# Gated sums, sixteen top-k rounds and batch 0's convolution woven into one line

### Which function is being tuned?

```python
# end of the first expert layer, 2 of 8 experts per row
g = a * sigmoid(b)
out = out + (einsum('bth,dh->btd', g, Wo) + bo) * comb[..., e:e + 1]
# second attention, 4 heads, 77 keys, the 32 best scores of each row
topv, topi = top_k(scores, 32)
attn = zeros_like(scores).at[bi, hi, ti, topi].set(softmax(topv))
c_t = einsum('btg,bgd->btd', attn.mean(axis=1), V)
x = layernorm(x_text) * (1 + mod_gate * scale_in) + mod_gate * shift_in
y = irfft(rfft(x, n=2 * L) * Kf)[:, :L] + x * D_skip
y = y * (1 + mod_gate * scale_out) + mod_gate * shift_out
xt = x_text + y
xt = xt + gelu(layernorm(xt) @ W1 + b1) @ W2 + b2
# then the last layer norm, and the last expert stage
```

### What does the change do?

One line of 16 slots replaces the stages. Before it, six tiles' sums (LEAD) are finished; slot n holds the four top-k rounds of tile n, and between its rounds the sum of tile n + 8 and the addition of tile n + 6. Kernel spectra and, in slots 9 to 15, batch 0's convolution up to the first feed-forward norms are hung between the rounds. Half of the gated sum and the norms move to ScalarE; the head mask and sum move to ScalarE and GpSimd (an exponential of what was left over is subtracted), and GpSimd adds b2. The gated loads are half as large, and the product of spectra works on two frequency groups at a time. The barrier goes. Batch 1's spectra follow the first feed-forward block. TensorE's orders outside this, and the computation, stay. The diff, cut to its core; most removed lines are left out, as the kernel before is above:

```diff
+LEAD = 6
...
                 def load_gated(i):
                     for k in range(NSEL):
-                        rowsb = scr_g[(k * NT + 4 * i) * P:(k * NT + 4 * i + 4) * P, :]
-                        load(sp, yg[i][:, k, :, :], rowsb.rearrange("(t p) n -> p t n", p=P), f"gy{i % 2}")
+                        rowsb = scr_g[(k * NT + 2 * i) * P:(k * NT + 2 * i + 2) * P, :]
+                        load(sp, yg[i][:, k, :, :], rowsb.rearrange("(t p) n -> p t n", p=P), f"gy{i % 4}")
...
                 load_gated(2)
...
                 load_gated(3)
                 sp.wait_ge(s["k_out"], 64)
                 load(sp, KL, scr_k.rearrange("(k p) n -> p k n", p=P), "k_in")
                 load(sp, DF, d["c_dftf"].rearrange("(k p) n -> p k n", p=P), "dft_in")
+                for i in (4, 5):
+                    sp.wait_ge(s[f"gy{i - 4}"], 32)
+                    load_gated(i)
+                sp.wait_ge(s["gy3"], 32)
+                load_gated(7)
+                sp.wait_ge(s["gy2"], 32)
+                sp.wait_ge(s["sum_ready"], 8)
+                load_gated(6)
...
+                for n in range(NT):
+                    if n + 1 < NT:
+                        scores(n + 1)
+                    if n + LEAD + 1 < NT:
+                        turn_sum(n + LEAD + 1)
+                    if n + LEAD < NT:
+                        out_B(n + LEAD)
+                    if 1 <= n <= 8:
+                        kernel_spectrum(n - 1)
+                    if n:
+                        turn_attn(n - 1)
+                    if n + 2 < NT:
+                        turn_u(n + 2)
+                    if n:
+                        film_in(n - 1)
+                    if n == 9:
+                        spectra(0, 0)
+                    elif n == 10:
+                        spectra(0, 1)
+                    elif n == 12:
+                        inverse(0, 0)
+                    elif n == 13:
+                        inverse(0, 1)
+                    elif n == 14:
+                        b1_folded()
+                        film_pair(0)
+                        film_pair(1)
+                    elif n == 15:
+                        film_pair(2)
+                        film_pair(3)
+                turn_E(0)
+                for f in range(HID1 // P):
+                    hidden(0, f)
+                    if f == 3:
+                        turn_attn(NT - 1)
+                    if f == 6:
+                        film_in(NT - 1)
+                pe.wait_ge(s["AT_sb"], NT)
+                turn_E(1)
+                for n in range(4):
+                    out_E(n)
+                pe.wait_ge(s["xTE_sb"], 4)
+                pe.wait_ge(s["film_sb"], NT)
+                spectra(1, 0)
+                for f in range(HID1 // P):
+                    hidden(1, f)
...
+                def half_sum(T):
+                    i = T // 2
+                    a.wait_ge(s[f"gy{i % 4}"], 32 * (i // 4 + 1))
+                    if T >= 2:
+                        a.wait_ge(s["sumT_ps"], T - 1)
+                    a.activation(G[:, T % 2, :], yg[i][:, 0, T % 2, :], ACT.Copy, scale=cw[:, 0, T:T + 1])\
...
+                def exp_top_and_rest(n):
+                    a.wait_ge(s["top_full"], n + 1)
+                    for h in range(H1):
+                        ins = a.activation(topx[:, n % 2, h, :], top[:, n % 2, h, :], ACT.Exp, bias=smC[:, n % 2, 3, h:h + 1],
+                                           accum_out=smC[:, n % 2, 0, h:h + 1])
+                    ins.then_inc(s["ex_sum"], 1)
+                    for h in range(H1):
+                        R_ = Rk[:, n % 2, h * S2:(h + 1) * S2]
+                        ins = a.activation(R_, R_, ACT.Exp, bias=smC[:, n % 2, 3, h:h + 1])
+                    ins.then_inc(s["rest_exp"], 1)
+                def put_attn(n):
...
+                half_sum(0)
+                half_sum(1)
+                for T in range(LEAD + 1):
+                    put_sumT(T)
+                    half_sum(T + 2)
+                    if T == LEAD - 1:
+                        norm_u(0)
                 put_uT(0)
...
+                for n in range(NT):
                     if n:
...
+                        half_sum(n + LEAD + 3)
+                    if 1 <= n <= 8:
+                        put_kernel(n - 1)
+                    if groups_of_four(n):
+                        norm_u(groups_of_four(n))
+                    if n:
+                        put_attn(n - 1)
+                    if n + 2 < NT:
+                        put_uT(n + 2)
+                    if n:
+                        put_film(n - 1)
+                    if n == 10:
+                        put_spectra(0, 0)
+                    elif n == 11:
+                        put_spectra(0, 1)
+                    elif n == 13:
+                        put_H(0)
+                    elif n == 14:
+                        scale_w1()
+                norm_E(0)
+                exp_top_and_rest(NT - 1)
                 put_xT(0)
...
+                for f in range(HID1 // P):
+                    gelu(0, f)
+                    if f == 3:
+                        put_attn(NT - 1)
+                        norm_E(1)
+                    if f == 6:
+                        put_film(NT - 1)
+                put_xT(1)
+                put_spectra(1, 0)
+                for f in range(HID1 // P):
+                    gelu(1, f)
...
+                def weights(n):
+                    q_, E = smC[:, n % 2], Ex[:, n % 2, :]
+                    p.wait_ge(s["ex_sum"], n + 1)
+                    own.done(p.tensor_tensor(q_[:, 1, :], q_[:, 0, :], negone[:], ALU.pow))
+                    own.settle()
+                    own.done(p.tensor_scalar(q_[:, 2, :], q_[:, 1, :], tmask[:, n:n + 1], None, ALU.mult))
+                    p.wait_ge(s["rest_exp"], n + 1)
+                    own.done(p.tensor_tensor(E, E, Rk[:, n % 2, :], ALU.subtract))
+                    own.settle()
+                    hE = E.rearrange("p (h k) -> p h k", h=H1)
+                    own.done(p.tensor_tensor(hE, hE, q_[:, 2, :].unsqueeze(2).broadcast_to([P, H1, S2]), ALU.mult))
+                    own.settle()
+                    own.done(p.tensor_tensor(E[:, 0:2 * S2], E[:, 0:2 * S2], E[:, 2 * S2:SW], ALU.add))
+                    own.settle()
+                    if n >= 2:
+                        p.wait_ge(s["AT_ps"], n - 1)
+                    p.tensor_tensor(a77[:, n % 2, :], E[:, 0:S2], E[:, S2:2 * S2], ALU.add).then_inc(s["attn_ready"], 1)
...
+                def x_in(n):
+                    p.wait_ge(s["film_sb"], n + 1)
+                    F_, o = filmS[:, n % 2, :], XIN[:, n - n % 4 + XSLOT[n % 4], :]
+                    own.done(p.tensor_tensor(F_[:, 0:D], F_[:, 0:D], U[:, n, :], ALU.mult))
+                    own.settle()
+                    p.tensor_tensor(o, F_[:, 0:D], F_[:, D:2 * D], ALU.add).then_inc(s["xin_ready"], 1)
...
+                for n in range(NT + 2):
+                    if groups_of_four(n):
+                        rstd_u(groups_of_four(n))
+                    if n >= 2:
+                        x_in(n - 2)
+                    if 1 <= n <= NT:
+                        weights(n - 1)
+                    if TB <= n < NT:
+                        for T in (2 * (n - TB), 2 * (n - TB) + 1):
...
                 def sum_gated(T):
-                    i, t = T // 4, T % 4
-                    v.wait_ge(s[f"gy{i % 2}"], 32 * (i // 2 + 1))
-                    if T >= 2:
-                        v.wait_ge(s["sumT_ps"], T - 1)
-                    ts(G[:, T % 2, :], yg[i][:, 0, t, :], cw[:, 0, T:T + 1], None, ALU.mult)
-                    own.settle()
-                    stt(G[:, T % 2, :], yg[i][:, 1, t, :], cw[:, 1, T:T + 1], G[:, T % 2, :], ALU.mult, ALU.add)\
+                    i = T // 2
+                    v.wait_ge(s["half_ready"], T + 1)
+                    v.wait_ge(s[f"gy{i % 4}"], 32 * (i // 4 + 1))
+                    stt(G[:, T % 2, :], yg[i][:, 1, T % 2, :], cw[:, 1, T:T + 1], G[:, T % 2, :], ALU.mult, ALU.add)\
                         .then_inc(s["sum_ready"], 1)
...
+                def add_B(T):
+                    v.wait_ge(s["oB_ps"], T + 1)
+                    v.tensor_tensor(X[:, T, :], X[:, T, :], ps[:, 4, 0:D], ALU.add).then_inc(s["xB_done"], 1)
...
+                def product(b, pair, r):
+                    ms = slice(2 * pair, 2 * pair + 2)
+                    Y, Z = YF[b][:, ms, r::2, :], YF[b][:, ms, 2 + r, :]
+                    xr, xi = XS[b][:, :, 0], XS[b][:, :, 1]
+                    both_j = lambda k: k.unsqueeze(2).broadcast_to([P, k.shape[1], 2, D])
+                    sign = (ALU.subtract, ALU.add)[r]
+                    k0a, k0b = ((KS0r, KS0i), (KS0i, KS0r))[r]
+                    kca, kcb = ((KSCr, KSCi), (KSCi, KSCr))[r]
+                    t4, u = tmpD[:, 0:4 * D].rearrange("p (m j n) -> p m j n", m=2, j=2), \
...
+                    own.settle()
+                    if r == 0:
```

(229 more changed lines are left out.)

794 lines of the change are left out of this document (265 added, 529 removed).

### What does the profiler show before the change?

The page is one execution under the profiler, slowest core; times in us unless marked ns, Lnnn a source line. Parts: engine busy times, 40 slices in busy tenths (PEclk is TensorE's granted clock), DMA queues, the critical chain, the costliest instruction groups (busy, mean ns, idle before and its releaser), DMA issues.

```text
span 828.6 us, 10713 instructions
## 1 busy us (share of the span) xinstructions
PE 674.3 (81%) x3380; PEld 378.4 (46%) x3380; DVE 571.2 (69%) x1711; ACT 302.2 (36%) x654; POOL 358.2 (43%) x386
## 2 busy tenths in 40 slices
PE   4798888539899999995897768776996999899971
PEld 2335544514354545453485333332542564657651
DVE  4879885566984848432688799998865695735266
ACT  2465554303637474621123435545211311031110
POOL 4665442036887878741110567777200120212020
PEclk9989998659999999997899689878895999999996
DMA  8930011201221212122980000300100000000003
GB/s 229 387 81 1 1 42 51 76 27 57 77 95 59 98 59 96 59 89 84 309 305 1 0 1 2 102 2 0 51 1 0 1 0 1 1 0 1 1 0 101
DMA packets 33087, 52.78 MB, mean 64 GB/s; under 512 B 8718, under 2 KB 21582, under 8 KB 32776
## 3 DMA queue, kind: packets, MB, share of 16 engines
q1 hardware_dynamic: 28040, 36.76, 13.4%
q0 software_dynamic: 4992, 15.34, 5.5%
HBM read 36.62 MB, written 15.47 MB: 63 GB/s over the span
## 4 chain that ended last, share of the span: by engine, by line
PE 43%; DVE 35%; ACT 8%; issue 6%; POOL 3%; DMA 2%; POOLq 1%; SPq 0%; DVEq 0%; ACTq 0%
PE ps L467 40%; DVE arena L1508 5%; DVE arena L2004 4%; DVE arena L2001 3%; DVE arena L1625 2%; DVE arena L1621 2%; DVE arena L1611 2%; DVE arena L333 2%; DVE kp L1508 2%; ACT arena L1070 2%; ACT arena L986 1%; ACT L1143 1%; DVE arena L1860 1%; DVE arena L1514 1%; DVE arena L1511 1%
## 5 line engine op out<-in xcount | busy, mean ns | idle before, releaser
L467 PE MATMUL ps<-arena 64*32 64x32 f32 (+10 forms) x2344 | 491.6, 398 | 24.2 <-DVE arena L1797 8.7
L467 PEld LDWEIGHTS ps<-arena 64*32 64x32 f32 (+7 forms) x2344 | 231.5, 153 | 215.3 <-issue 165.6
L986 ACT ACTIVATE arena<-ps 128x512 f32<-128x512 f32 (+4 forms) x252 | 120.9, 492 | 269.8 <-PE ps L467 133.1
L328 POOL TENSOR_SCALAR rstd<-mv 128x1 f32<-128x1 f32 (+2 forms) x30 | 13.7, 457 | 236.0 <-DVE mv L322 183.5
L1860 DVE TENSOR_TENSOR arena<-ps,arena 128x512 f32<-128x512 f32 x39 | 26.9, 689 | 76.8 <-ACT arena L1143 76.3
L1389 POOL DMA_INDIRECT scr_g<-arena,destU x39 | 48.8, 1250 | 35.9 <-DVE arena L1860 26.8
L1347 POOL TENSOR_TENSOR arena<-arena 128x616 f32<-128x616 f32 x32 | 38.9, 1216 | 50.6 <-DVE arena L1613 50.5
L1380 POOL DMA_INDIRECT arena<-scr_z,idsU x39 | 49.5, 1270 | 23.1 <-PE ps L703 11.6
L2004 DVE MATCH_REPLACE8 arena<-arena 128x77 f32<-128x77 f32 x256 | 54.0, 221 | 0.0
L1143 ACT ACTIVATE arena<-ps 128x512 f32<-128x512 f32 x39 | 23.3, 598 | 83.3 <-PE ps L467 83.2
L1281 ACT ACTIVATE arena<-ps,b1p 128x512 f32<-128x512 f32 x32 | 22.0, 687 | 75.7 <-PE ps L467 75.7
(11 more groups left out here) (204 smaller groups left out, 988.3 us busy)
## 6 DMA issues: line engine op xcount, KB each, us to landing
arena<-in_w1t SPq DMA_DIRECT2D x8, 1024.0 KB, 14.9
arena<-scr_g SPq DMA_DIRECT2D x8, 1024.0 KB, 7.8
X<-in_x SPq DMA_DIRECT2D x2, 1024.0 KB, 6.7
scr_z<-arena SPq DMA_DIRECT2D x4, 512.0 KB, 2.8
arena<-in_c_dftf SPq DMA_DIRECT2D x1, 2048.0 KB, 16.0
arena<-in_L_xattn_W SPq DMA_DIRECT2D x2, 1024.0 KB, 6.6
out<-X SPq DMA_DIRECT2D x16, 128.0 KB, 1.8
scr_k<-arena SPq DMA_DIRECT2D x4, 256.0 KB, 8.2
```

The costliest lines, as they stand in the source:

```text
L467: return pe.matmul(o, l, r, start=first, stop=final)
L986: return a.activation(o, i, ACT.Copy)
```

### How long did it take before?

| what | before |
|---|---|
| time, median of 3 (lowest to highest) | 831.45 us (830.63 to 831.57) |
| the profiled execution: its time, its span | 830.58 us, 828.6 us |
| busy PE, PEld | 674.3 us (81%), 378.4 us (46%) |
| busy DVE, ACT, POOL | 571.2 us (69%), 302.2 us (36%), 358.2 us (43%) |
| busy DVE in 450 to 470 us, in 550 to 574 us | 18.65 of 20 us, 23.76 of 24 us |
| busy PE in 450 to 470 us, in 660 to 680 us | 11.44 of 20 us, 20.00 of 20 us |
| mean granted TensorE clock of the span, of full speed | 0.902 |

### What happened to the run time?

Slower: a run takes 2.9% more time than it did.

The kernel after takes 855.92 us (854.81 to 857.71) against 831.51 us before: ratio 1.0292, interval 1.0278 to 1.0306. It is slower by 24.4 us. The profiled execution took 857.82 us, its span is 856.0 us.

The account below looks back on a forecast made before the run. The kernel before was taken as bound by VectorE through sums and top-k, then by TensorE from the barrier on. Starting the first hidden block 43 us earlier gave 831 - 43 + 15 + 7 - 3 - 11 = 796 us, range 772 to 820.

Parts of the forecast that it names:

- the first hidden block starts near 595: First hidden block, after which TensorE is nearly full to the end: begins near 595, 43 us earlier than before.
- the line of slots opens: Before slot 0: opens near 423, as only six sums precede it instead of sixteen.
- VectorE's own work in the slots: All sixteen slots: 92 us of top-k rounds and 62 of work hung between them, 154 in all.
- waits in slots 0 to 9: Slots 1 to 8: a ring of 9.5 us per slot against some 7.8 of VectorE loses 14 us.
- waits for the convolution in slots 10 to 15: Slots 10 and 13: waits for batch 0's spectra and inverse lose some 12 us more.
- start of the block before the end of the slots: End of the slots: the first hidden block starts within the last slot, 8 us before its end.
- A ring of 9.5 us per slot in slots 1 to 8: Exponentials, weights, transpose, copy, film matmul and its copy close once per slot, 9.5 us against some 7.8 of VectorE.
- Batch 1's spectra were given back: Behind the first hidden block: sixteen spectrum matmuls of batch 1 move there and cost some 15 us.
- The 3 and the 11 us: Savings: 3 for the film pair no longer inside, 11 for shorter norm waits and batch 1's products overlapping the hidden block.
- 15 + 7 - 3 - 11: After the block's start: 15 for batch 1's spectra, 7 waiting for its products between its halves, less 3 and 11 saved.
- The slow end named in the prediction: All slots: the ring and a lower granted clock stretch each to 14 us, about 845 in all; slower had chance 0.04.

Follow-up runs that it names:

- the reordered kernel: Against the kernel after, batch 0's convolution put ahead of the last tile's attention transpose in TensorE's queue and of its copy in ScalarE's; 839.18 us, ratio 1.0094.

### Why was the prediction wrong?

It forecast 796 us, range 772 to 820, and a chance of 0.94 for faster. The kernel got slower, to 855.9.

**The main cause: the top-k and batch 0's convolution take turns in slots 10 to 15.** These six slots took 116 us. With the convolution taken out and done as one block after the last slot, six bare slots took 52, the block 78, and the kernel 866.36 us: only 10.4 us of the convolution were hidden. The reason is the order of two in-order queues. TensorE had the inverse transforms, the folding of b1 and the film pairs behind the transpose of the last tile's attention; this transpose waits for the last round, ScalarE's exponentials and GpSimd's weights, up to 15.3 us at a time, and in the last 9 to 10 of these the inverse was ready. VectorE's next piece waits for those matmuls, the next rounds stand behind it, and these end in the next transpose. With the same work in the same slots but the convolution first in both queues the kernel took 839.2 us, 16.7 less, and the six slots 100. Moving the film rows ahead of the first two gated sums took off another 6.9. Both together gave 832.24 us against 831.67 before: the two orders are the whole measured loss. They are not the whole distance to the forecast; 36 us of that are left.

**The forecast that the first hidden block starts near 595 failed; it started at 647.9.** Taken apart by the windows:

| term | forecast | measured |
|---|---|---|
| the line of slots opens | 423 | 438.8 |
| VectorE's own work in the slots | 154 | 154.6 |
| waits in slots 0 to 9 | 14 | 15.5 |
| waits for the convolution in slots 10 to 15 | 12 | 39.2 |
| start of the block before the end of the slots | 8 | 0 |

- *The waits for spectra and inverse, "some 12 more", were the main error, 27 us.* The forecast named slots 10 and 13, where VectorE waited 11.1 and 8.9, or 20 instead of 12. It put the film pairs of slots 14 and 15 at nothing; VectorE awaited their results for 12.8 and 5.2 us. What stood ahead of the matmuls in TensorE's queue, and of their copies in ScalarE's, was not in the forecast: with the convolution first in both, the waits in these six slots fell from 39.2 to 21.9, which is 17 of the 27. The other 10 stayed, above all the film pairs' 13.6, and no run took those apart.
- *The opening came 16 us late.* The first gated sums waited for ScalarE's halves until 407.9, and the film rows, whose inputs were there at 395.7 when they were put first, stood behind them on VectorE; with the rows first it opened at 430.8. Some 3 of the 16 us lie ahead of the changed stretch, as VectorE's first operation there started at 392.5 in this execution and at 389.7 in the one before. The rest was not taken apart.
- *The block did not start within the last slot.* It waited 3.5 us for the bias b1, which VectorE adds as the last operation of slot 15.

**A ring of 9.5 us per slot in slots 1 to 8 was right in size and wrong in cause.** Slots 3 to 8 took 8.8 to 10.0. But with the ring's exponentials and subtraction left out they took almost the same, and the time, on top of both orders, fell only from 832.24 to 828.77 us. TensorE's own list in such a slot, scores, sum, kernel spectrum, transposes and film, fills it; the forecast compared the ring with VectorE's work alone. Only in the bare slots of the kernel with the convolution behind them, where TensorE was busy in 28.7 of 52.5 us and no other engine was full, did the ring set the pace, of 9.3 us.

**Batch 1's spectra were given back nearly as forecast, 15 against 12.4 by twice the 6.2 us that half of them took off when left out.** The 15 does not follow from the row named for it: 16 of "50 matmuls" in 36.4 us would be 11.6. TensorE's timeline before shows that its 100 entries were something else:

```profile
585.32 4.62 PE L467 MATMUL ps<-gb_ffn,arena 128*128 128x1 f32 x32 [0.72 <-ACTq L313]
589.80 31.90 PE L467 MATMUL ps<-arena 128*128 128x512 f32 x68
```

The first 32 fold b1, and the other 68 are 34 matmuls of two entries each (eight matmuls left out were 16 entries less); 16 of 34 in 31.90 make 15.

**The 3 and the 11 us that the forecast then subtracted, the 11 for shorter norm waits and overlap, mostly did not come.** From the first hidden block to the end it took 208.1 instead of 190.5, 17.6 more, where the terms given back (15 + 7 - 3 - 11) came to 8. TensorE's timeline shows where; before, the turning for the third feed-forward block, which stands behind batch 1's inverse:

```profile
720.42 0.71 PE L909 MATMUL ps<-ident,arena 128*128 128x128 f32 x4
```

and after, the two halves of that inverse (the second with what follows it) and the same turning:

```profile
710.42 8.67 PE L479 MATMUL ps<-arena 128*128 128x512 f32 x16 [2.77 <-issue]
722.82 29.52 PE L479 MATMUL ps<-arena 128*128 128x512 f32 x96 [3.73 <-DVE arena L2215]
752.18 1.04 PE L895 MATMUL ps<-ident,arena 128*128 128x128 f32 x8
```

Up to this turning it took 104.3 us instead of 82.3, 22 more, which is the forecast's 15 + 7; the waits of 2.8 for ScalarE's copies of the spectra, which ended at 710.3, and 3.7 for VectorE's products are that 7. Behind it only 4.4 were gained, not 14. This is why both orders together only reach the kernel before: the block starts 15.6 us earlier, and the rest lasts 17.2 longer.

**The slow end named in the prediction** put the loss into a stretching of every slot to 14 us, 845 us in all. (That sum, from a start at 647 with 22 given back, comes out only if the 3 and the 11 are subtracted too.) That the block did start at 647.9 is luck: the line opened 16 us later than assumed there, and a slot took 13.1 on average, 9 up to slot 9 and 19 from 10 on. Part of the stretching was the clock, which was named: its mean was 0.71 of full in slots 10 to 15. In the reordered kernel a film pair took 1.88 us at a granted clock of 1.00, in a busy stretch, and 3.76 at 0.50, behind a wait of 3.7 and the folding of b1 (6.8 us, at 0.50 too): the two levels of 2.4 and 1.2 GHz. In the kernel after a pair took 3.76 behind the same folding and 3.78 after a pause of 1.5. No run tried the clock alone, so its share of the 39.2 us of waiting stays open.

### What carries over to other kernels?

Work that is woven into the gaps of a chain has to stand ahead, in every in-order queue that it shares with the chain, of the instruction that waits for the chain; otherwise it is done in turns with it, however free the engines are. Here that order alone gave back 16.7 of the 24.4 us. Before counting busy time as hidden, take each wait in the new order, ask when its releaser is done, and look at what is ready and queued behind it. And price what moves to the far side of the join: there the engine may be full.

### What did the runs show of the hardware?

VectorE and GpSimd slowed each other, for which the prediction had allowed nothing. GpSimd's power of 128x4, 1.03 us before and in most slots after, took 4.66 while VectorE multiplied spectra. It stands ahead of the transpose that TensorE waited 15.3 us for. GpSimd's timeline after:

```profile
569.75 4.66 POOL L1591 TENSOR_TENSOR arena<-arena,negone 128x4 f32<-128x4 f32 x1 [6.63 <-ACT arena L1279]
...
665.80 5.65 POOL L1623 TENSOR_TENSOR arena<-arena,rows 128x1024 f32<-128x1024 f32 x2
```

VectorE's timeline after has the same two additions, batch 0's fold alone and batch 1's beside GpSimd's b2:

```profile
523.78 2.36 DVE L2172 TENSOR_TENSOR arena<-arena 128x1024 f32<-128x1024 f32 x2 [1.91 <-POOL arena L1612]
...
665.88 6.66 DVE L2172 TENSOR_TENSOR arena<-arena 128x1024 f32<-128x1024 f32 x2 [18.11 <-POOL arena L1612]
```

2.36 became 6.66. Undisturbed, an addition of b2 took 2.35 us (later in the same kernel); two of them and the fold make 7.06, and both engines were through 6.7 us after the first began, almost as if in turn. The Trainium skill, "SBUF — State Buffer", section "Who interferes with whom", says that VectorE and GpSimd share a pair of ports by an exclusive lock; the trace agrees, with these 6.66 us against 2.36.
